# The softplus polynomial of a Mamba-style layer computed on GpSimd between the expert weighting and the mask

**Profiler page.** The page is one execution under the profiler, slowest core; times in us unless marked ns, Lnnn a source line. Parts: engine busy times, 40 slices in busy tenths (PEclk is TensorE's granted clock), DMA queues, the critical chain, the costliest instruction groups (busy, mean ns, idle before and its releaser), DMA issues.

```text
span 1072.8 us, 19565 instructions
## 1 busy us (share of the span) xinstructions
PE 992.9 (93%) x7286; PEld 868.8 (81%) x7286; DVE 770.2 (72%) x1639; ACT 383.5 (36%) x1138; POOL 354.7 (33%) x373
## 2 busy tenths in 40 slices
PE   6475899999999999999999999999999999999989
PEld 5453697988889797888979788898979788897878
DVE  3548496977869596886959698695958788694732
ACT  1134234433424344343433434343334434342210
POOL 1023234151423415151342415142341515223222
PEclk9987899999999999999999999999999999999989
DMA  9430000000000000000000000000000000000000
GB/s 353 178 120 20 21 2 3 26 1 27 1 27 1 8 20 2 26 2 26 2 27 1 2 26 2 26 2 27 2 1 26 1 27 1 12 2 7 1 6 6
DMA packets 13346, 28.65 MB, mean 27 GB/s; under 512 B 3425, under 2 KB 9761, under 8 KB 12577
## 3 DMA queue, kind: packets, MB, share of 16 engines
q1 hardware_dynamic: 13216, 26.94, 7.3%
HBM read 24.84 MB, written 2.10 MB: 25 GB/s over the span
## 4 chain that ended last, share of the span: by engine, by line
PE 63%; DVE 23%; issue 5%; DMA 3%; POOL 2%; ACT 2%; SPq 1%; DVEq 0%; ACTq 0%; POOLq 0%
PE ps_y L778 11%; PE ps_g L756 9%; PE ps_u L767 9%; PE ps L620 5%; PE ps L655 5%; DVE conv L1298 5%; PE ps L637 3%; PE ps L645 3%; DMA x_in<-xt 3%; PE ps L596 3%; PE ps L730 3%; DVE conv_th L1308 3%; PE ps L679 2%; PE ps L686 2%; DVE q_rotary L1201 2%
## 5 line engine op out<-in xcount | busy, mean ns | idle before, releaser
L1062 POOL TENSOR_TENSOR hT<-gu,e_wT 128x512 f32<-128x512 f32 x96 | 132.1, 1381 | 274.6 <-DVE gu L1378 170.4
L756 PE MATMUL ps_g<-xnT,w_sb 128*128 128x128 f32 x1536 | 191.4, 278 | 0.2 <-DVE gu L1370 0.2
L756 PEld LDWEIGHTS ps_g<-xnT,w_sb 128*128 128x128 f32 x1536 | 182.1, 193 | 11.3 <-issue 10.2
L767 PE MATMUL ps_u<-xnT,v_sb 128*128 128x128 f32 x1536 | 187.7, 275 | 0.0
L767 PEld LDWEIGHTS ps_u<-xnT,v_sb 128*128 128x128 f32 x1536 | 182.2, 192 | 2.0 <-issue 0.4
L778 PE MATMUL ps_y<-w_sb,hT 128*128 128x256 f32 x768 | 183.0, 382 | 0.0
L778 PEld LDWEIGHTS ps_y<-w_sb,hT 128*128 128x128 f32 x768 | 138.5, 190 | 26.7 <-issue 11.5
L1201 DVE TENSOR_TENSOR q_rotary<-ps,c_sb 32x512 f32<-32x512 f32 (+1 forms) x192 | 133.1, 693 | 25.5 <-ACT qT L869 20.0
L878 ACT ACTIVATE probs<-probs,neg_max 128x128 f32<-128x128 f32 x256 | 99.0, 394 | 64.5 <-DVE neg_max L1230 64.5
L975 ACT ACTIVATE g_th<-ps_g 128x512 f32<-128x512 f32 x96 | 56.8, 591 | 171.4 <-PE ps_g L756 168.0
L1298 DVE SCALAR_TENSOR_TENSOR conv<-xpad,p_sb,conv 128x128 f32<-128x128 f32 x240 | 108.5, 475 | 0.7
(11 more groups left out here) (150 smaller groups left out, 1446.0 us busy)
## 6 DMA issues: line engine op xcount, KB each, us to landing
w_sb<-w SPq DMA_DIRECT2D x2, 3072.0 KB, 17.6
ctx_sb<-ctxT SPq DMA_DIRECT2D x16, 256.0 KB, 3.0
v_sb<-v SPq DMA_DIRECT2D x1, 3072.0 KB, 18.2
x_in<-xt SPq DMA_DIRECT2D x16, 128.0 KB, 3.2
x_res<-xt SPq DMA_DIRECT2D x16, 128.0 KB, 2.9
w_sb<-w_o SPq DMA_DIRECT2D x1, 2048.0 KB, 9.1
out<-x SPq DMA_DIRECT2D x16, 128.0 KB, 2.8
win_sb<-w_in SPq DMA_DIRECT2D x1, 1160.0 KB, 11.4
```

What stands on the lines that cost most here:

```text
L756: ins = mm(ps_g[:, j * P:(j + 1) * P], w1_sb[:, c, g * GW + j * P:g * GW + (j + 1) * P], xnT[:, 2, c, :], start=(c == 0), stop=(c == DC - 1))
L767: ins = mm(ps_u[:, j * P:(j + 1) * P], v1_sb[:, c, g * GW + j * P:g * GW + (j + 1) * P], xnT[:, 2, c, :], start=(c == 0), stop=(c == DC - 1))
L1062: gp.tensor_tensor(hT[:, g % 2, :, :], gu[:, g % 2, :].rearrange("p (c n) -> p c n", c=GC), e_wT[:, t % 2, :].unsqueeze(1).to_broadcast([P ...
```

**Timings so far.**

- measured time: 1074.29 us
- profiled execution, its own time / span: 1074.58 / 1072.8 us
- TensorE (PE) busy: 992.9 us, 93%
- VectorE (DVE) busy: 770.2 us, 72%
- ScalarE (ACT) busy: 383.5 us, 36%
- GpSimd (POOL) busy: 354.7 us, 33%, 373 instructions
- chain that ended last: PE 63%, DVE 23%, issue 5%, DMA 3%, POOL 2%, ACT 2%
- mean granted TensorE clock: 0.983 of full speed

**Computes.**

```python
def reference(x, ctx, seg_id, ...):
    x = x + cross_attention(layernorm(x), ctx, seg_id)   # 16 heads, a key window of 9 per row
    x = x + scan_block(layernorm(x))
    x = x + mixture_of_experts(layernorm(x))             # 32 experts, top 8, F = 96
    return x

def scan_block(x):
    zxbcdt = einsum('btd,pd->btp', x, W_in)
    z = zxbcdt[..., :512]
    xBC = zxbcdt[..., 512:1152]
    dt = softplus(zxbcdt[..., 1152:] + dt_bias)          # 8 heads
    xBC = silu(causal_conv4(xBC) + conv_b)
    xh, Bm, Cm = split(xBC)
    dA = exp(dt * -exp(A_log))
    # h = h * dA + dt * B * x ; y = h . C
    y = (scan(dA, dt, Bm, xh, Cm) + D * xh) * silu(z)
    return rmsnorm(y) * norm_w @ W_out.T
```

**Modification.** The seven instructions of `d_dt1` that evaluate the polynomial are taken from VectorE. A new GpSimd step `p_poly` does the same with 13 instructions (one multiply by a constant, then six pairs of an add and a multiply), each waiting for the one before through a semaphore. It stands in GpSimd's order behind `p_w2` and in front of `p_mk`. `d_dt2` waits for its last step. Nothing moves in the orders of the other engines.

```diff
@@ -117,8 +117,8 @@
               "a_t2:5 a_gt2:6 a_t3:5 a_zth:5 a_e00:4 a_t4:5 a_gt3:6 a_e01:4 a_gt4:6 a_klat:3 a_xT0:3 a_e10:4 "
               "a_e11:4 a_qc:3 a_cth:5 a_kT:3 a_gt5:6 a_dec:5 a_xh:5 a_p00:4 a_p01:4 a_p10:4 a_p11:4 a_yT:5 a_o0:4 "
               "a_o1:4 a_sq:5 w_act:4 a_q0:3 a_xT2:5",
-    "gpsimd": "p_w4:7 p_xd:6 p_xs:6 p_w5:7 p_r3:6 p_r4:6 p_r2:5 p_r1:3 p_keep:6 p_w0:6 p_w1:6 p_w2:6 p_mk:3 p_din:5 "
-              "p_n0:4 p_n1:4 p_w3:6",
+    "gpsimd": "p_w4:7 p_xd:6 p_xs:6 p_w5:7 p_r3:6 p_r4:6 p_r2:5 p_r1:3 p_keep:6 p_w0:6 p_w1:6 p_w2:6 p_poly:5 "
+              "p_mk:3 p_din:5 p_n0:4 p_n1:4 p_w3:6",
     "vector": "w_dve:5 d_l3a:6 d_q0:4 d_l3b:6 d_x1:5 d_l2a:5 d_qa0:4 d_l2b:5 d_q1:4 d_q2:4 d_qa1:4 d_l1a:3 d_lgc:6 "
               "d_lg0:6 d_gs0:6 d_qa2:4 d_dt0:5 d_gp0:6 d_lg1:6 d_q3:4 d_gs1:6 d_c10:5 d_qa3:4 d_l1b:3 d_c20:5 "
               "d_c11:5 d_c30:5 d_c21:5 d_gs2:6 d_c31:5 d_mk0:4 d_c12:5 d_mx0:4 d_gp1:6 d_c13:5 d_dt1:5 d_gp2:6 "
@@ -320,6 +320,7 @@
         pad_bc = sem("pad_bc_copied")
         pad_x = sem("pad_x_copied")
         dt_raw = sem("dt_biased")
+        poly_step = sem("softplus_polynomial_steps")
         dt_step = sem("softplus_steps")
         dt_abs = sem("dt_abs_done")
         soft_end = sem("softplus_end")
@@ -394,7 +395,7 @@
         w_pT = sem("wide_pT_copied")
         w_pv = sem("wide_pv_done")
         w_attn = sem("wide_o_copied")
-        SOFT = 12
+        SOFT = 5
 
         def reuse(eng, s, value):
 
@@ -1045,6 +1046,16 @@
                 gp.tensor_tensor(xh_dt[:], xh[:].rearrange("p (h c) -> p h c", h=NH),
                                  dt8[:, 8, :].unsqueeze(2).to_broadcast([P, NH, PH]), ALU.mult).then_inc(xhdt_done, 1)
 
+            def softplus_poly(t):
+                q, poly = dt8[:, 5, :], dt8[:, 6, :]
+                chain = Steps(pool, poly_step, t, 13)
+                pool.wait_ge(dt_step, t * SOFT + SOFT)
+                reuse(pool, a_done, t)
+                chain.link(gp.tensor_scalar(poly, q, 1.0 / 15, None, ALU.mult))
+                for k in (13, 11, 9, 7, 5, 3):
+                    chain.link(gp.tensor_scalar(poly, poly, 1.0 / k, None, ALU.add))
+                    chain.link(gp.tensor_tensor(poly, poly, q, ALU.mult))
+
             def skip(t):
                 pool.wait_ge(xh_copied, t + 1)
                 reuse(pool, ysq_done, t)
@@ -1065,7 +1076,7 @@
 
             pool.wait_ge(s_setup_misc, 1)
             steps = {"p_keep": keep, "p_r1": norm(0), "p_r2": norm(1), "p_r4": norm(2), "p_r3": scanT, "p_mk": mask_,
-                     "p_din": z, "p_xd": xh_, "p_xs": skip}
+                     "p_din": z, "p_poly": softplus_poly, "p_xd": xh_, "p_xs": skip}
             for b in range(NB):
                 steps[f"p_n{b}"] = normalise(b)
             for g in range(G):
@@ -1270,16 +1281,12 @@
                 chain.link(v.reciprocal(den, den))
                 chain.link(v.tensor_tensor(s, u, den, ALU.mult))
                 chain.link(v.tensor_tensor(q, s, s, ALU.mult))
-
-                chain.link(v.tensor_scalar(poly, q, 1.0 / 15, None, ALU.mult))
-                for k in (13, 11, 9, 7, 5):
-                    chain.link(v.scalar_tensor_tensor(poly, poly, 1.0 / k, q, ALU.add, ALU.mult))
-                chain.link(v.scalar_tensor_tensor(poly, poly, 1.0 / 3, q, ALU.add, ALU.mult))
                 assert chain.k == SOFT
 
             def softplus_end(t):
                 raw, absv, u, den, s, q, poly, pos, dt, a = [dt8[:, i, :] for i in range(10)]
                 chain = Steps(dve, soft_end, t, 2)
+                dve.wait_ge(poly_step, (t + 1) * 13)
 
                 chain.link(v.scalar_tensor_tensor(poly, poly, 1.0, s, ALU.add, ALU.mult))
                 chain.link(v.scalar_tensor_tensor(poly, poly, 2.0, pos, ALU.mult, ALU.add))
```

**Predicted.** TensorE was taken to carry the kernel, running dry once a round while waiting for VectorE's activated convolution. 1074.3 us plus 62 us of VectorE waiting for GpSimd's polynomial gave 1136 us, range 1121 to 1157 us.

**Effect.** The edit cost 8.0% of the run time.

The changed kernel took 1159.93 us, the median of four runs (1156.91 to 1162.50), against 1073.89 us for the kernel before: a ratio of 1.0801, interval 1.0782 to 1.0819, or 86.0 us more. The forecast had been 1136 us, with 1121 to 1157 as its range: the direction was right, and the time was above the range.

A forecast was written before the change was run, and what follows sets the result against it.

The forecast's parts named there:

- the saving on VectorE is worth nothing: VectorE, directly before a gate product waiting 0.27 us for TensorE: the freed 1.4 us a round only lengthen that wait.
- GpSimd begins only behind the expert weighting: GpSimd's order: the polynomial waits behind the weighting (to 525.55), takes thirteen at 0.30 us, 3.9 us, and ends about 529.5.
- a multiply on eight columns is near an add: GpSimd's polynomial: a small multiply should cost near an add by a constant, 0.22 us, next dependent instruction 0.30 us after it.
- VectorE and all behind it slip by about 4.1 us in a round: VectorE wants the polynomial at 525.25, waits about 4.1 us more; next gate step and all taps slip as much; 62 us.
- the mask and the decay input go later on GpSimd without being felt: GpSimd behind the polynomial: both go 4 us later, unfelt because their readers are late themselves.
- Fourteen full rounds at 4.1 us and two at the ends: Sum over the kernel: fourteen full rounds at 4.1 us, two thinner end rounds at about 2.5 us, 62 us.
- slips too, so no engine catches up: TensorE's next gate product needs VectorE's delayed gate step and slips with it, about 4.1 us a round.
- The strongest way to the other side: TensorE's other queued work swallows the slip and 1.4 us shorten its 22.6 us of waits: 1068 us; faster: 0.02.

**Why the time came out above the forecast.**

The main cause of the slowdown is where GpSimd begins the polynomial. It stands behind an expert weighting that itself waits for a VectorE product of the same round, so it runs when VectorE already wants its result. VectorE stands still for 4.25 us in a round, and TensorE, whose next gate product needs VectorE's next step, for 3.88 us. With the same 13 instructions one place earlier, in front of that weighting, the kernel took 1090.75 us instead of 1159.93 us (the kernel before: 1073.89 us, and 1072.79 us when it was timed beside the 1090.75), and VectorE's wait was 0.54 us. A second cost comes on top: behind each of these idle stretches TensorE's granted clock was 0.50 for a while, which is worth 22 to 25 us of the 86.0.

That the saving on VectorE is worth nothing: right. The forecast said that the seven small instructions lie in front of a gate product that waits for TensorE anyway. A kernel with no polynomial at all, and no wait for one, took 1073.92 us, 0.9998 times the kernel before (0.9983 to 1.0014). The wait in front of that product went from 0.27 to 1.67 us.

That GpSimd begins only behind the expert weighting and then needs 13 x 0.30 = 3.9 us: right. It began 0.08 us behind the weighting and took 3.91 us. The guess that a multiply on eight columns is near an add held: 0.20 us against 0.23 to 0.25 us.

That VectorE and all behind it slip by about 4.1 us in a round, together 62 us: right as far as it goes. VectorE's wait was 4.25 us; the prediction's own times give 529.45 - 525.25 = 4.2. With TensorE's idle time filled by dummy matmuls, and thus the clock kept at 1.00, a round took 65.71 us against 61.55 before, 4.16 us more, and the kernel 1141.68 us. About 3.5 us of that are the last tile's dummy matmuls, which met no wait, so the wait alone gives some 1138 us, close to the forecast. That the 62 us fit so well is in part luck: the forecast added fourteen rounds at 4.1 us and two thin ones at 2.5 us, and the trace has 15 idle stretches, all of 3.88 to 4.04 us, the last two too; 15 x 4.16 is the same 62 us.

That the mask and the decay input go later on GpSimd without being felt: right but for one tile. TensorE waited for the decay input once, in an early tile, 3.7 us where it had been 0.2 us.

The step that failed is the sum, "Fourteen full rounds at 4.1 us and two at the ends", which stopped at the wait. It priced TensorE's slip at its own length, "slips too, so no engine catches up", and had no term for what TensorE does behind the new idle stretch, as if it resumed at the speed at which it had stopped. It didn't. In the round read from the trace its granted clock was 1.00 before the idle 3.88 us, 0.50 from the first matmul behind it, and 1.00 again some 6 us later. The 16 matmuls of the gate product took 3.75 us instead of 1.95 us, the two transposes behind them 0.63 instead of 0.38 us, the next group 2.96 instead of 1.89 us: 3.12 us more. After all 15 such idle stretches the first group took 3.0 us or more. TensorE's busy time for the same 7286 matmuls rose by 36.3 us. Part of it came back, since the later wait for the activated convolution shrank by 10.5 us: TensorE arrived there later too. It could not take up all of it, for the slower matmuls hold VectorE up as well, and the convolution that TensorE still waits for there comes later: in the round read, VectorE's next product that needs the up products of TensorE waited 1.82 us, and with the dummy matmuls in place not at all (in all, such products waited 53.6 and 34.9 us). What is left, 25.8 us in 15 rounds, is 1.7 us in a round. The comparison of the rounds with and without the dummy matmuls gives 67.36 - 65.71 = 1.65 us. That is the term that the sum lacked: 62 us of waiting and some 25 us of clock make 87 us, and 86.0 were measured. By the whole times, 1159.93 against some 1138 us, the clock is 22 us, so 22 to 25 us is as exact as it gets. It was the clock and not GpSimd's additional work, for GpSimd does the same with the dummy matmuls in place and the kernel is 18.3 us faster with them.

The Trainium skill, page "TensorE: Matmul & The Clock Gate", section "HAM oscillation — how this bites in real kernels", describes bursts of matmuls with waits for transfers between them, each of which starts at the low clock, and reckons the loss as half of the time spent there. This trace agrees in the round read: from the first matmul at 568.81 the low clock lasted to about 574.9, and half of that 6.1 us is the 3.1 us by which those matmuls grew. In two of the 15 rounds the burst began at the fast clock, which fell within 0.8 us.

The strongest way to the other side, that TensorE has so much other work that the slip is swallowed (1068 us), did not come about: its order has nothing ready in front of the gate product that needs VectorE's step, and it stood idle there 15 times.

The range, 1121 to 1157 us, covered only a longer or shorter GpSimd step. It should have held the case that a new idle stretch of nearly 4 us on the engine that carries the kernel costs more than its own length.

**What to carry to other kernels.**

When a step moves to another engine, read when that engine can begin it in its own order, and when the reader wants it: here one place in the order made 69 us of difference (1159.93 against 1090.75) while the work was the same. The saving directly in front of a wait for another engine was worth nothing. And a new idle stretch of nearly 4 us on TensorE cost more than the delay: the delay, plus what the matmuls behind it lost at the lower clock, less what later waits gave back, 4.16 + 1.65 us in a round here.

**What the runs showed of the hardware that was not expected.**

- After 3.88 to 4.04 us of idle time TensorE resumed at a granted clock of 0.50 in 13 of 15 rounds, and in the other two the clock fell to 0.50 within 0.8 us; the first group took 3.03 to 3.76 us in all 15. After 2.07 to 2.24 us (seven GpSimd instructions instead of thirteen) the first group was slow in 9 of 15 rounds, 2.53 to 3.53 us instead of 2.02. After 0.77 to 0.79 us (the polynomial in front of the weighting) it was slow in none of 13; the other two rounds of that kernel had 1.29 us and a fast group, and 2.32 us and a slow one (2.54 us). The same idle time had both outcomes, so a mean over rounds is needed.
- Dummy matmuls in the idle stretch made the kernel 18.3 us faster: 16 of them, 3.71 us, in front of the product that waits.
- One of the float32 dummy matmuls of the program is two instructions in the trace: 34 of 96 columns showed as 68 and took 7.56 us to the next start, 0.222 us each. A count of matmuls from the source times the duration of one instruction from the trace gave half the time. The four transposes of xh are four instructions (x4).
- A VectorE instruction on 128x8 numbers with two operands from SBUF, 0.17 us alone, took 1.14 us while GpSimd ran its 128x512 expert weighting (531.17 to 532.44), and ended with it, at 532.47; so in 15 of 16 tiles. The Trainium skill, page "GPSIMD Engine Reference", section "Specifications", says that GpSimd's interfaces to SBUF are shared with VectorE, with contention against VectorE instructions that have two SBUF inputs or are in a 2-port performance mode. The trace agrees for the two inputs. One input was enough in another place (whether in that mode, the trace does not show): in the kernel before, VectorE's addition of a constant to 128x8 numbers (L1267), with one, took 1.24 us in the 15 tiles in which the weighting had started 0.1 us ahead of it, and 0.17 us in the one where none ran.
